# Graph layers on one core: no wait at the turns' ends, masks placed elsewhere between the layers, and idle identity products on TensorE

## The chip, the core and the metric

The kernel runs on one core of one Trainium2 chip. The metric is the device time of one execution in microseconds. Engines are TensorE (PE, with its weight loads as PEld), VectorE (DVE), ScalarE (ACT), GpSimd (POOL) and SyncE (SP, which issues DMAs). They run side by side and wait for one another by semaphores.

## The reference, cut to what matters

Two graph layers over 5000 nodes of 128 features, with an adjacency matrix of 5000 x 5000 zeros and ones:

```python
h = relu(layernorm(x))
adj0 = adj * (y @ y.T);  adj0 = adj0 / max(adj0.sum(1), 1e-12)
x = x + 0.9 * (adj0 @ h) + 0.1 * h0
h = relu(layernorm(x))
Wh = h @ W
e = leaky_relu(Wh @ a1 + (Wh @ a2).T, slope 0.2)
att = softmax(where(adj > 0, e, -9e15))
x = x + relu(att @ Wh)
```

The kernel factors the second layer's softmax. On each side of the kink of the leaky ReLU, exp(f1 + f2) is a product of a row factor and a column factor. So each edge falls into one of two masks (positive or negative sign of f1 + f2), and the layer is two products of a 0/1-like mask with scaled features.

## The kernel before

**First layer** (to about 313 us of the span). The 5000 nodes are 40 units of 125 rows, ten groups of four. TensorE merges adjacency and class codes (line 497), ScalarE turns that into an edge mask (line 697), VectorE picks out the edges of the same class (line 1039), and TensorE sums neighbours (line 513). Each group then gets its layer norm, its transposes (line 522) and its projection by W (line 529).

**Between the layers** (about 313 to 380 us). The last group's tail runs alone:

- `stage_a` on ScalarE (line 668) copies out the last sums and raises `staged`; the layer norm of the last group follows on VectorE and ScalarE; then four transposes on TensorE (`transpose_h`, line 522), a ReLU copy on ScalarE (line 677), four float32 projections on TensorE (`project`, line 529) and a copy out of PSUM on ScalarE (`collect`, line 683).
- VectorE then finds two maxima over all partitions: `pm_set` (line 1141), a transpose of 2 columns on TensorE (line 554), a reduction (line 1143), a small product on TensorE (line 557), a copy (line 1146). `sm` is derived from these. ScalarE takes exponentials of it (lines 813 and 814, `bd_set`), VectorE scales them (lines 1160 and 1161).
- Features are scaled group by group: `scale_features(c)` on VectorE (line 1171, two instructions), a cast on ScalarE (`hi_features`, line 771), the rest on VectorE (`low_features`, line 1179, raises `xm_set`). Group 4 is scaled on ScalarE (line 763). Before `low_features(0)` VectorE also needs the mean of Wh from TensorE (`mean_wh`, line 561, which waits for `hsb`, line 1255), scaled at line 1258.

**Second layer** (about 340 us to the end). Ten turns, one for each group of 500 target nodes. A turn has ten quads of four source tiles. For each quad ScalarE compares f1 with f2 (`compare`, line 739, four instructions in the first turn and three in the others, the fourth then on VectorE at line 1088), VectorE makes the positive mask (`positive`, line 1101) and the negative one (`negative`, line 1109), and TensorE multiplies: 4 target tiles x 4 source tiles x 2 masks = 32 products of 258 columns (line 582). A turn is 320 such products. There are two buffers for comparisons (`C_SLOTS`) and five for masks (`M_SLOTS`); `m_used` tells VectorE that a quad's masks have been read. `tile_done` counts target tiles whose sums are complete, ScalarE evacuates each tile from PSUM (`evacuate`, line 780, two instructions each, raises `evac`), and VectorE and ScalarE finish the group while the next turn runs. In turn q ScalarE reaches `evacuate(q - 1)` after the comparisons of its first three quads.

The order on each engine is the order in which the code is written; nothing reorders it. At a turn's end TensorE waits for its own last product and raises `m_used` by hand, since that product raises `tile_done`:

```python
if c < QUADS - 1:
    last.then_inc(m_used, 1)
else:
    pe.wait_ge(tile_done, q * T + T)
    pe.sem_inc(m_used, 1)
```

After the last turn comes a tail in two parts (`TAIL`: target tiles 0 to 2, then tile 3). On ScalarE it is in the order all four evacuations, `edgeless` (line 789) and `divide` (line 796) of part 0, then of part 1. On VectorE it is lines 1275 to 1284 for each part, then line 1291, and then the output DMA.

Of the kernel before, what the change touches and what calls it, by code (L numbers as in the profile page):

```python
# [88 lines left out]
EARLY_QUADS = 3  # L89
# [10 lines left out]
DEVIATION_AT = 9  # L100
H0_AT = 7
# [55 lines left out]
def graph_layers(nc, x, adj, h0, y, w, a1, a2, out, spill, f1_dram):  # L157
    with ExitStack() as ctx:
# [290 lines left out]
        def _(pe):  # L449
# [92 lines left out]

            pe.wait_ge(mask_set, STEPS)
            pe.wait_ge(wh_out, GROUPS - 1)
            pe.wait_ge(f12_set, 1)
            nc.tensor.transpose(ps[0:EARLY, 2, 0:P], f12[:, 0:EARLY], ident[:]).then_inc(f1t_raw, 1)
            transpose_h(GROUPS - 1, ps[:, 0:2, :])
# [18 lines left out]
            def turn(q, first=False):  # L566
                for c in range(QUADS):
                    if first:
                        pe.wait_ge(xm_set, c + 1)
                    pe.wait_ge(mp_set, q * QUADS + (c + 1))  # L570
                    pe.wait_ge(mn_set, q * QUADS + (c + 1))
                    for t in range(T):
                        if first and c == 0 and t == 1:
                            pe.wait_ge(mw_set, 1)
                        if first and c == 0 and t == T - 1:
                            pe.wait_ge(f1t_set, 2)
                        if c == 0 and not first:
                            pe.wait_ge(evac, q * T + (t + 1 - T))
                        for j in range(T):
                            k = T * c + j  # L580
                            for m, src in enumerate((mpos, mneg)):
                                last = nc.tensor.matmul(  # L582
                                    acc_b[:, t, m, :], src[:, c % M_SLOTS, j * GW + t * RB:j * GW + t * RB + P],
                                    xm[:, k, m].rearrange("p h c -> p (h c)"),
                                    start=(k == 0), stop=(k == NT - 1))
                        if c == QUADS - 1:
                            last.then_inc(tile_done, 1)
                    if c < QUADS - 1:
                        last.then_inc(m_used, 1)
                    else:  # L590
                        pe.wait_ge(tile_done, q * T + T)
                        pe.sem_inc(m_used, 1)

            pe.wait_ge(none_left, 2)
            for q in range(GROUPS):
                turn(q, first=q == 0)

        @block.scalar
        def _(act):
# [132 lines left out]
            def compare(q, c, ks):  # L732
# [9 lines left out]
                last.then_inc(above_act, 1)  # L742
# [10 lines left out]
            collect(GROUPS - 1, ps[:, 2:4, :])  # L753

# [62 lines left out]
            compare(0, 2, range(T))  # L817
            act.wait_ge(f12_set, 2)
            for c in range(GROUPS):
                hi_features(c)  # L820
                if c == 0:
                    act.wait_ge(row_set, 2)
                    nc.scalar.activation(ac, ac, ACT.Exp).then_inc(ac_set, 1)
                    nc.scalar.activation(cc, cc, ACT.Exp).then_inc(ac_set, 1)
                elif c + 2 < QUADS:
                    compare(0, c + 2, range(T))
# [8 lines left out]
        def _(dve):  # L835
# [305 lines left out]
            nc.vector.tensor_reduce(pm[:, 1:2], top, AX.X, ALU.max).then_inc(pm_set, 1)  # L1141
            dve.wait_ge(pm_raw, 1)
            chain(nc.vector.tensor_reduce(gt, ps[0:2, 4, 0:P], AX.X, ALU.max))
            nc.vector.tensor_scalar(dg, ident[0:2, 0:2], gt, None, ALU.mult).then_inc(dg_set, 1)
            dve.wait_ge(gm_raw, 1)
# [12 lines left out]
            positive(0, 2)  # L1158
# [97 lines left out]
            negative(0, 2)  # L1256
# [59 lines left out]
```

## Time and profile before

| what | value |
|---|---|
| time, median of 3 runs | 715.73 us (715.26 to 716.4) |
| profiled execution, own time | 715.84 us |
| span of the profiled execution | 713.9 us |
| TensorE matmul busy | 651.1 us (91%) |
| VectorE busy | 466.5 us (65%) |
| ScalarE busy | 502.2 us (70%) |
| TensorE busy from 313 to 337 us | about 4.7 us |

The span is what the profiler recorded; the execution's own time is 1.94 us more. Busy shares are averages over stages with different limits, so the stages are read one by one: the stretch between the layers from 313 to 380 us, a turn's end, and the tail.

### The profile page before, as it was taken

What the parts mean: (1) busy time and instruction counts of PE and PEld (TensorE: products, weight loads), DVE (VectorE), ACT (ScalarE), POOL (GpSimd) and SP (SyncE); (2) the same over time, 40 slices, a digit from 0 to 9 for tenths busy, and PEclk for the clock granted to TensorE, in tenths of its full rate; (3) what the DMA queues carried; (4) which work ended last, traced back from release to release, by engine and by line L of the source; (5) the groups of instructions that cost most, each with busy time, mean ns of one, the idle gap of its engine ahead of it and who ended that gap; (6) DMA issues with size and microseconds to landing.
All of it is one profiled execution on the core that took longest, in us unless ns stands there. A gap on an engine that the chain in (4) does not pass through costs nothing.

```text
span 713.9 us, 15831 instructions
## 1 busy us (share of the span) xinstructions
PE 651.1 (91%) x6530; PEld 573.0 (80%) x6530; DVE 466.5 (65%) x1054; ACT 502.2 (70%) x813; POOL 119.0 (17%) x182
## 2 busy tenths in 40 slices
PE   0589999999999999952999999999999999999994
PEld 0469899999998899942787888888888888888884
DVE  6667686676676765866798756565656565647452
ACT  3698787877877787755879585757576766666633
POOL 3907014435353442000000000000000000000000
PEclk9999999999999999995899999999999999999998
DMA  9999999999999999611022404040420000000000
GB/s 185 112 108 144 169 144 182 167 146 167 160 163 167 145 127 112 74 30 44 1 70 92 158 2 159 2 159 1 158 61 16 1 16 1 15 2 16 1 15 15
DMA packets 36827, 62.57 MB, mean 88 GB/s; under 512 B 9919, under 2 KB 30321, under 8 KB 35476
## 3 DMA queue, kind: packets, MB, share of 16 engines
q0 software_dynamic: 12800, 25.01, 35.0%
q1 hardware_dynamic: 22918, 36.00, 14.8%
q8 instruction: 52, 0.85, 0.5%
q10 hardware_dynamic: 1038, 0.56, 0.4%
q14 instruction: 19, 0.16, 0.1%
HBM read 121.15 MB, written 15.40 MB: 191 GB/s over the span
## 4 chain that ended last, share of the span: by engine, by line
PE 74%; DMA 9%; DVE 8%; ACT 6%; issue 2%; POOL 0%; ACTq 0%; DVEq 0%
PE ps L582 45%; PE ps L513 18%; PE ps L497 9%; DMA arena<-in_adj_dram 4%; DMA arena<-in_L_gnn_h_dram 2%; ACT arena L739 2%; ACT mask L697 1%; DMA arena<-class_code 1%; DVE arena L1179 1%; PE ps L529 1%; DVE arena L1171 1%; ACT arena L649 1%; DMA class_code<-mask 1%; DVE stage L1171 1%; DVE arena L1101 1%
## 5 line engine op out<-in xcount | busy, mean ns | idle before, releaser
L582 PE MATMUL ps<-arena 128*128 128x258 f16 x3200 | 361.3, 274 | 5.5 <-PE ps L582 2.4
L582 PEld LDWEIGHTS ps<-arena 128*128 128x128 fp8e5 x3200 | 312.0, 98 | 54.9 <-issue 7.8
L697 ACT ACTIVATE mask<-ps 128x1000 fp8e5<-128x1000 f32 x200 | 199.0, 1008 | 44.9 <-PE ps L497 43.1
L513 PE MATMUL ps<-arena 128*128 128x257 f16 x1600 | 210.2, 274 | 1.8 <-DVE arena L1039 1.5
L739 ACT ACTIVATE arena<-arena 128x500 fp8e5<-128x500 f32 x310 | 192.4, 700 | 14.4 <-DVE arena L1101 14.4
L1039 DVE TENSOR_SCALAR arena<-mask 128x1000 fp8e5<-128x1000 uint8 x200 | 138.8, 695 | 79.4 <-ACT mask L697 76.5
L513 PEld LDWEIGHTS ps<-arena 128*128 128x128 fp8e5 x1600 | 147.7, 97 | 20.6 <-DVE arena L1039 2.4
L1101 DVE SCALAR_TENSOR_TENSOR arena<-mask,const,arena 128x500 int32<-128x500 int32 x100 | 73.9, 739 | 121.8 <-ACT arena L739 68.9
L497 PE MATMUL ps<-arena 128*128 128x125 fp8e5 x1400 | 107.1, 220 | 11.6 <-DMA arena<-class_code 6.8
L423 POOL DMA_DIRECT2D arena<-in_adj_dram x140 | 93.7, 676 | 118.0 <-PE ps L497 107.1
L497 PEld LDWEIGHTS ps<-arena 128*128 128x128 fp8e5 x1400 | 92.2, 99 | 18.5 <-DMA arena<-class_code 6.9
L780 ACT ACTIVATE stage<-ps,arena 128x258 f32<-128x258 f32 x40 | 19.0, 475 | 87.9 <-PE ps L582 87.0
L1109 DVE SCALAR_TENSOR_TENSOR arena<-mask,const,arena 128x500 int32<-128x500 int32 x100 | 73.8, 738 | 2.2
L1088 DVE TENSOR_SCALAR arena<-arena 128x500 fp8e5<-128x500 f32 x90 | 42.5, 472 | 0.2 <-DVE arena L1179 0.2
L796 ACT ACTIVATE stage<-stage,rec 128x128 f32<-128x128 f32 x40 | 12.9, 391 | 11.3 <-DVE stage L1219 10.1
L780 ACT ACTIVATE arena<-ps,arena 128x258 f32<-128x258 f32 x40 | 18.7, 468 | 0.0
L430 POOL TENSOR_TENSOR arena<-arena 128x512 f32<-128x512 f32 x5 | 6.4, 1273 | 56.9 <-ACT arena L668 56.9
L672 ACT ACTIVATE inv<-mv,const 128x4 f32<-128x4 f32 x10 | 3.0, 298 | 17.5 <-DVE mv L986 17.5
L924 DVE TENSOR_SCALAR arena<-xs,mv,inv 128x128 f32<-128x128 f32 x52 | 15.2, 340 | 0.0
L497 PE MATMUL ps<-arena,mask 128*128 128x125 fp8e5 x200 | 15.1, 218 | 0.0
L522 PE MATMUL ps<-ident,arena 128*128 128x128 f32 x40 | 6.6, 290 | 8.7 <-DVE arena L924 8.7
L497 PEld LDWEIGHTS ps<-arena,mask 128*128 128x128 fp8e5 x200 | 13.0, 98 | 0.9 <-ACT mask L697 0.2
(143 smaller groups left out, 287.9 us busy)
## 6 DMA issues: line engine op xcount, KB each, us to landing
mask_spill<-mask SPq DMA_DIRECT2D x20, 625.0 KB, 10.3
mask<-mask_spill SPq DMA_DIRECT2D x5, 2500.0 KB, 9.8
arena<-in_adj_dram POOLq DMA_DIRECT2D x35, 327.7 KB, 23.8
arena<-in_adj_dram POOLq DMA_DIRECT2D x35, 219.2 KB, 21.8
arena<-f_row SPq DMA_DIRECT2D x10, 250.0 KB, 6.3
xs<-in_x_dram SPq DMA_DIRECT2D x9, 256.0 KB, 5.9
arena<-in_L_gnn_h_dram SPq DMA_DIRECT2D x9, 256.0 KB
out_dram<-xs SPq DMA_DIRECT2D x10, 224.0 KB
```

The costliest lines, as they stand in the source:

```text
L423: pool.dma_start(block_of(u)[lo:hi, c0:c1], adj[u * RB + lo:u * RB + hi, c0:c1]).then_inc(landed(u)[0][piece], 16)
L497: last = nc.tensor.matmul(banks[:, i // 4, i % 4 * RB:(i % 4 + 1) * RB], block_of(u)[:, c:c + P], pick[:, g % 2, t * RB:(t + 1) * RB], sta ...
L513: last = nc.tensor.matmul(acc_a(u), gbuf[:, s % 4, i, :], hm[:, k, 0:F + F1], start=(k == 0), stop=(k == NT - 1))
L582: last = nc.tensor.matmul(acc_b[:, t, m, :], src[:, c % M_SLOTS, j * GW + t * RB:j * GW + t * RB + P], xm[:, k, m].rearrange("p h c -> p ( ...
L697: nc.scalar.activation(mask[:, g % HALF, o * KS:(o + 1) * KS, t * RB:(t + 1) * RB].rearrange("p (b k) c -> p b k c", b=2), banks_of(("octe ...
L739: last = nc.scalar.activation(above[:, c % C_SLOTS, j, :], f1b[:, q % HALF * GW:(q % HALF + 1) * GW], ACT.Relu, bias=sf2[:, k:k + 1], scal ...
L780: last = nc.scalar.activation(raw[m][:, t].rearrange("p h c -> p (h c)"), acc_b[:, t, m, :], ACT.Copy, scale=factor[:, dsn(g4 + t, 1)])
L924: last = nc.vector.tensor_scalar(dst[:, t, :], one(xs, k), mv[:, dsn(k, 1), 0], inv[:, dsn(k, 1)], ALU.subtract, ALU.mult)
L1039: nc.vector.tensor_scalar(gbuf[:, s % 4, :, 0:RB], mask[:, g % HALF, o * KS:(o + 1) * KS, t * RB:(t + 1) * RB].bitcast(U8), float(SAME_COD ...
L1088: last = nc.vector.tensor_scalar(above[:, c % C_SLOTS, j, :], f1b[:, q % HALF * GW:(q % HALF + 1) * GW], nf2[:, k:k + 1], 2.0, ALU.is_gt, ...
L1101: nc.vector.scalar_tensor_tensor(mpos[:, c % M_SLOTS, 0:QUAD_W].bitcast(I32), edges(q, c), edge_bits.bitcast(I32), above[:, c % C_SLOTS].r ...
L1109: nc.vector.scalar_tensor_tensor(mneg[:, c % M_SLOTS, 0:QUAD_W].bitcast(I32), edges(q, c), edge_bits.bitcast(I32), mpos[:, c % M_SLOTS, 0: ...
```

## The change

There are five edits.

1. At the end of a turn TensorE neither waits nor raises `m_used`; VectorE waits for `tile_done` itself where the mask buffer was last read by quad 9 of a turn.
2. In the last turn the last four quads (`LAST_QUADS`) are multiplied target tile by target tile, so tile 0 is complete 96 products before the end, tile 1 64 and tile 2 32 products before.
3. Between the layers the comparison of quad 2 and half of that of quad 3 stand on ScalarE right behind `collect`, ahead of the exponentials; the masks of quad 2 stand on VectorE in the two waits for TensorE inside the maximum.
4. In the loop over the feature groups the masks of quad c + 1 (not c + 2) follow `scale_features(c + 1)`, and the second half of the comparison of quad 3 follows `hi_features(1)`.
5. TensorE multiplies the identity by itself, 32 times after `stage_a` of the last unit and 16 times before `mean_wh`, into a PSUM bank that nobody reads.

```diff
+KEEP = (32, 16)
+LAST_QUADS = 4
+            def keep_going(n):
+                for i in range(n):
+                    nc.tensor.matmul(ps[:, 7, 0:P], ident[:], ident[:], start=True, stop=True)
...
+            pe.wait_ge(staged, UNITS)
+            keep_going(KEEP[0])
             transpose_h(GROUPS - 1, ps[:, 0:2, :])
...
+            keep_going(KEEP[1])
             mean_wh()
...
+                together = QUADS if q < GROUPS - 1 else QUADS - LAST_QUADS
...
+                    if c >= together:
+                        continue
...
                     if c < QUADS - 1:
                         last.then_inc(m_used, 1)
-                    else:
-                        pe.wait_ge(tile_done, q * T + T)
-                        pe.sem_inc(m_used, 1)
+                for t in range(T):
+                    for c in range(together, QUADS):
+                        scatter(t, c)
...
                 if n >= M_SLOTS:
-                    dve.wait_ge(m_used, n - M_SLOTS + 1)
+                    before, b = (n - M_SLOTS) // QUADS, (n - M_SLOTS) % QUADS
+                    if b == QUADS - 1:
+                        dve.wait_ge(tile_done, (before + 1) * T)
+                    else:
+                        dve.wait_ge(m_used, before * (QUADS - 1) + b + 1)
...
                 low_features(c)
                 scale_features(c + 1)
-                if c + 2 < QUADS:
-                    positive(0, c + 2)
-                    negative(0, c + 2)
+                if 3 <= c + 1 < QUADS:
+                    positive(0, c + 1)
+                    negative(0, c + 1)
```

VectorE around the scaling of the first features, before the change (L1101 is the positive mask of quad 2, L1109 its negative mask, L1160 and L1161 the scaled exponentials, L1171 the first scaled features, L1258 the scaled mean, L1179 `low_features(0)`):

```order
L1157 TENSOR_SCALAR arena<-arena 128x40
L1101 SCALAR_TENSOR_TENSOR arena<-mask,const,arena 128x500
L1160 TENSOR_SCALAR arena<-arena 128x40
L1161 TENSOR_SCALAR arena<-arena 128x40
L1171 TENSOR_TENSOR stage<-arena 128x4x129 x2
L1253 TENSOR_REDUCE arena<-arena 128x1
L1254 TENSOR_SCALAR arena<-arena 128x1
L1255 TENSOR_SCALAR arena<-ident,arena 128x128
L1109 SCALAR_TENSOR_TENSOR arena<-mask,const,arena 128x500
L1258 TENSOR_SCALAR arena<-ps,arena 128x128
```

The same engine in the changed kernel, where the maximum is found (line 1165 was 1141, 1168 was 1143, 1169 was 1144 and 1172 was 1146; 1125 and 1133 are the two masks):

```order
L1165 TENSOR_REDUCE arena<-arena 128x1
L1125 SCALAR_TENSOR_TENSOR arena<-mask,const,arena 128x500
L1168 TENSOR_REDUCE arena<-ps 2x1
L1169 TENSOR_SCALAR arena<-ident,arena 2x2
L1133 SCALAR_TENSOR_TENSOR arena<-mask,const,arena 128x500
L1172 COPY arena<-ps 128x2
```

The masks of quad 2 moved from the stretch of the scaled exponentials and the mean up into the two waits of the maximum, so that nothing but small steps stands between line 1172 and the first scaled features.

ScalarE from the projection's copy (line 683) to the first casts, before (L739 is the comparison, L813 to L824 the exponentials and a copy, L771 the cast):

```order
L739 ACTIVATE arena<-arena 128x500 x4
L683 COPY arena<-ps 128x4x130
L813 ACTIVATE arena<-arena 128x40
L814 ACTIVATE arena<-arena 128x40
L816 COPY arena<-ps 4x128
L739 ACTIVATE arena<-arena 128x500 x4
L771 CAST arena<-stage 128x4x2x129
L823 ACTIVATE arena<-arena 128x40
L824 ACTIVATE arena<-arena 128x40
L771 CAST arena<-arena 128x4x2x129
```

And in the changed kernel (756 is the comparison, 700 the copy, 833 to 839 the exponentials and the copy, 791 the cast):

```order
L756 ACTIVATE arena<-arena 128x500 x4
L700 COPY arena<-ps 128x4x130
L756 ACTIVATE arena<-arena 128x500 x6
L833 ACTIVATE arena<-arena 128x40
L834 ACTIVATE arena<-arena 128x40
L836 COPY arena<-ps 4x128
L838 ACTIVATE arena<-arena 128x40
L839 ACTIVATE arena<-arena 128x40
L791 CAST arena<-stage 128x4x2x129
L791 CAST arena<-arena 128x4x2x129
```

Six comparison instructions now stand between the copy and the exponentials, and none between the exponentials and the first cast.

TensorE from the last transposed column of f1 to the second layer in the changed kernel (523 was 522, 530 was 529, 559 was 551, 562 was 554, 565 was 557, 569 was 561, 580 was 582; 547 is the identity product):

```order
L552 MATMUL ps<-ident,arena 36x128
L547 MATMUL ps<-ident 128x128 x32
L523 MATMUL ps<-ident,arena 128x128 x4
L530 MATMUL ps<-wx,arena 128x130 x4
L559 MATMUL ps<-ident,arena 4x128
L562 MATMUL ps<-ident,arena 2x128
L565 MATMUL ps<-arena 128x2
L547 MATMUL ps<-ident 128x128 x16
L569 MATMUL ps<-wx,arena 128x128
L580 MATMUL ps<-arena 128x258 x3200
```

The two rows of L547 are new; the others stand in the order that they had.

## Rows read from the trace of the kernel before

**Rows 1.** The page's chain that ended last, shares by line.

```profile
PE ps L582 45%; PE ps L513 18%; PE ps L497 9%; DMA arena<-in_adj_dram 4%; DMA arena<-in_L_gnn_h_dram 2%; ACT arena L739 2%; ACT mask L697 1%; DMA arena<-class_code 1%; DVE arena L1179 1%; PE ps L529 1%; DVE arena L1171 1%; ACT arena L649 1%; DMA class_code<-mask 1%; DVE stage L1171 1%; DVE arena L1101 1%
```

**Rows 2.** Timeline, TensorE, between layers: start, length, instruction, count, idle before and releaser.

```profile
321.84 1.11 PE L522 MATMUL ps<-ident,arena 128*128 128x128 f32 x4 [8.68 <-DVE arena L924]
323.73 2.07 PE L529 MATMUL ps<-wx,arena 128*128 128x130 f32 x8 [0.78 <-ACT arena L677]
327.75 0.38 PE L551 MATMUL ps<-ident,arena 128*4 128x128 f32 x1 [1.94 <-DVE arena L1118]
...
330.02 0.56 PE L557 MATMUL ps<-arena 2*128 2x2 f32 x2 [0.72 <-DVE arena L1144]
337.21 0.79 PE L561 MATMUL ps<-wx,arena 128*128 128x128 f32 x2 [6.64 <-DVE arena L1255]
339.64 39.29 PE L582 MATMUL ps<-arena 128*128 128x258 f16 x320 [1.63 <-issue]
380.16 2.05 PE L582 MATMUL ps<-arena 128*128 128x258 f16 x17 [1.23 <-ACT arena L780]
```

**Rows 3.** Stretches: length, busy time of five engines, granted clock, DMA share, GB/s.

```profile
317.00:318.00 1.00, 0.00 (x0) 0.00 (x0) 0.87 (x4) 0.00 (x0) 0.00 (x0) 0.83 0.40 113
...
344.00:345.00 1.00, 1.00 (x7) 0.68 (x6) 1.00 (x2) 0.90 (x2) 0.00 (x0) 0.51 0.00 0
```

**Rows 4.** Timeline, TensorE, earlier float32 projections at the full granted clock.

```profile
309.35 1.06 PE L529 MATMUL ps<-wx,arena 128*128 128x130 f32 x8
310.24 1.93 PE L513 MATMUL ps<-arena 128*128 128x257 f16 x16
```

**Rows 5.** Timeline, VectorE and ScalarE, from the projection's copy to the first features.

```profile
325.89 0.57 ACT L683 COPY arena<-ps 128x520 f32<-128x520 f32 x1
...
329.34 0.28 DVE L1143 TENSOR_REDUCE arena<-ps 2x1 f32<-2x128 f32 x1 [0.55 <-PE ps L554]
...
331.05 0.33 ACT L813 ACTIVATE arena<-arena 128x40 f32<-128x40 f32 x1 [4.59 <-DVE arena L1149]
...
331.65 2.51 ACT L739 ACTIVATE arena<-arena 128x500 fp8e5<-128x500 f32 x4
...
334.20 0.74 DVE L1101 SCALAR_TENSOR_TENSOR arena<-mask,const,arena 128x500 int32<-128x500 int32 x1 [2.19 <-ACT arena L739]
334.85 0.24 DVE L1160 TENSOR_SCALAR arena<-arena 128x40 f32<-128x40 f32 x1
...
335.28 1.30 DVE L1171 TENSOR_TENSOR stage<-arena 128x516 f32<-128x516 f32 x2
...
336.67 1.06 ACT L771 CAST arena<-stage 128x1032 f16<-128x1032 f32 x1 [2.50 <-DVE stage L1171]
...
338.05 0.35 DVE L1258 TENSOR_SCALAR arena<-ps,arena 128x128 f32<-128x128 f32 x1 [0.24 <-PE ps L561]
338.31 1.22 DVE L1179 TENSOR_TENSOR arena<-stage,arena 128x1032 f16<-128x1032 f32 x1
```

**Rows 6.** Timeline, VectorE, the last group's features in the first turn.

```profile
373.90 1.23 DVE L1179 TENSOR_TENSOR arena<-arena 128x1032 f16<-128x1032 f32 x1 [1.13 <-ACT arena L771]
```

**Rows 7.** Timeline, a turn's end: the second tile's evacuation, the next turn's first products.

```profile
414.60 0.47 ACT L780 ACTIVATE arena<-ps,arena 128x258 f32<-128x258 f32 x1
...
416.27 1.94 PE L582 MATMUL ps<-arena 128*128 128x258 f16 x16 [0.30 <-PE ps L582]
```

**Rows 8.** TensorE's waits from 400 us on: line, releaser, sum, times, longest.

```profile
PE ps L582 <- PE ps L582: 2.4, 8, 0.3
```

**Rows 9.** Timeline, the last turn: TensorE's products, and VectorE's last mask.

```profile
669.02 35.80 PE L582 MATMUL ps<-arena 128*128 128x258 f16 x320 [0.30 <-PE ps L582]
...
688.39 0.73 DVE L1109 SCALAR_TENSOR_TENSOR arena<-mask,const,arena 128x500 int32<-128x500 int32 x1
```

**Rows 10.** Timeline, the tail: the last evacuation, and ScalarE's first step.

```profile
705.23 0.47 ACT L780 ACTIVATE arena<-ps,arena 128x258 f32<-128x258 f32 x1
...
706.64 0.98 ACT L789 ACTIVATE arena<-arena,den 128x128 f32<-128x128 f32 x3 [0.94 <-DVE den L1277]
```

More of the change, by code:

```diff
@@ L88 @@
 SLOT_W = QUAD_W + 4
-EARLY_QUADS = 3
+LAST_QUADS = 4
 ACT_K = T - 1
@@ L561, in mean_wh, with scatter, turn @@
                 nc.tensor.matmul(ps[:, 2, 0:F], hsb, wx[:, 0:F], start=True, stop=True).then_inc(mean_raw, 1)
+            keep_going(KEEP[1])
             mean_wh()
-            def turn(q, first=False):
+            def scatter(t, c):
+                for j in range(T):
+                    k = T * c + j
+                    for m, src in enumerate((mpos, mneg)):
+                        last = nc.tensor.matmul(
+                            acc_b[:, t, m, :], src[:, c % M_SLOTS, j * GW + t * RB:j * GW + t * RB + P],
+                            xm[:, k, m].rearrange("p h c -> p (h c)"),
+                            start=(k == 0), stop=(k == NT - 1))
+                if c == QUADS - 1:
+                    last.then_inc(tile_done, 1)
+                return last
+            def turn(q):
+                together = QUADS if q < GROUPS - 1 else QUADS - LAST_QUADS
                 for c in range(QUADS):
-                    if first:
+                    if q == 0:
                         pe.wait_ge(xm_set, c + 1)
@@ L571, in turn @@
                     pe.wait_ge(mn_set, q * QUADS + (c + 1))
+                    if c >= together:
+                        continue
                     for t in range(T):
-                        if first and c == 0 and t == 1:
+                        if q == 0 and c == 0 and t == 1:
                             pe.wait_ge(mw_set, 1)
-                        if first and c == 0 and t == T - 1:
+                        if q == 0 and c == 0 and t == T - 1:
                             pe.wait_ge(f1t_set, 2)
-                        if c == 0 and not first:
+                        if c == 0 and q:
                             pe.wait_ge(evac, q * T + (t + 1 - T))
[L579 to L587, printed above, removed]
+                        last = scatter(t, c)
                     if c < QUADS - 1:
                         last.then_inc(m_used, 1)
-                    else:
-                        pe.wait_ge(tile_done, q * T + T)
-                        pe.sem_inc(m_used, 1)
+                for t in range(T):
+                    for c in range(together, QUADS):
+                        scatter(t, c)
             pe.wait_ge(none_left, 2)
             for q in range(GROUPS):
-                turn(q, first=q == 0)
+                turn(q)
         @block.scalar
@@ L730, in _, with compare @@
             nc.scalar.copy(f1t[0][0:EARLY, :], ps[0:EARLY, 2, 0:P]).then_inc(f1t_set, 1)
-            def compare(q, c, ks):
+            def compare(q, c, ks, last_ks=True):
                 n = q * QUADS + c
@@ L741, in compare @@
                                                 bias=sf2[:, k:k + 1], scale=SIGN_SCALE, saturate=False)
-                last.then_inc(above_act, 1)
+                if last_ks:
+                    last.then_inc(above_act, 1)
             deviation(GROUPS - 1)
@@ L753, in _ @@
             collect(GROUPS - 1, ps[:, 2:4, :])
+            compare(0, 2, range(T))
+            compare(0, 3, range(2), last_ks=False)
             def hi_features(c):
@@ L816, in _ @@
             nc.scalar.copy(f1t[1][0:NT - EARLY, :], ps[0:NT - EARLY, 6, 0:P]).then_inc(f1t_set, 1)
-            compare(0, 2, range(T))
+            act.wait_ge(row_set, 2)
+            nc.scalar.activation(ac, ac, ACT.Exp).then_inc(ac_set, 1)
+            nc.scalar.activation(cc, cc, ACT.Exp).then_inc(ac_set, 1)
             act.wait_ge(f12_set, 2)
@@ L820, in _ @@
                 hi_features(c)
[L821 to L825, printed above, removed]
+                if c == 1:
+                    compare(0, 3, range(2, T))
+                if 2 <= c < QUADS - 2:
                     compare(0, c + 2, range(T))
@@ L1141, in _ @@
             nc.vector.tensor_reduce(pm[:, 1:2], top, AX.X, ALU.max).then_inc(pm_set, 1)
+            positive(0, 2)
             dve.wait_ge(pm_raw, 1)
@@ L1144, in _ @@
             nc.vector.tensor_scalar(dg, ident[0:2, 0:2], gt, None, ALU.mult).then_inc(dg_set, 1)
+            negative(0, 2)
             dve.wait_ge(gm_raw, 1)
@@ L1157, in _ @@
             nc.vector.tensor_scalar(cc, sc, SLOPE - 1.0, 0.0, ALU.mult, ALU.min).then_inc(row_set, 1)
-            positive(0, 2)
             dve.wait_ge(bd_set, 2)
@@ L1255, in _ @@
             nc.vector.tensor_scalar(hsb, ident[:], 0.0, hs1, ALU.mult, ALU.add).then_inc(hsb_set, 1)
-            negative(0, 2)
             dve.wait_ge(mean_raw, 1)
```

## The prediction

> **What bounds the kernel now.** I read the page's chain first, then the stretches from 313 to 380 us, then the timelines of the three places that the change touches. The chain says that the second layer's products are 45% of the span [rows 1]. There TensorE runs without a break: 320 products in 35.80 us [rows 9]. Only three things besides these products set the end. The first is the stretch between the layers, where TensorE is nearly idle and VectorE and ScalarE hand one another short steps [rows 2, 5]. The second is the turn's end, where TensorE waits for itself, eight times 0.3 us [rows 8]. The third is the tail behind the last product [rows 10].
>
> Between the layers one more fact matters. The first turn takes 39.29 us instead of 35.80, and still TensorE sits idle 1.23 us before turn 1 until ScalarE has evacuated a tile [rows 2]. So TensorE's pace in the first turn is not its bound. The bound is the loop of scaled features on VectorE and ScalarE, from low_features(0) at 338.31 to low_features(9) at 373.90 [rows 5, 6], with ScalarE's comparisons and evacuation behind it. Whatever moves low_features(0) moves the whole rest by the same amount. Whatever only makes TensorE faster there moves nothing.
>
> **The change part by part.**
>
> *Masks and comparisons between the layers.* ScalarE is idle 4.59 us behind the projection's copy, which starts at 325.89 and lasts 0.57 [rows 5]. The comparison of quad 2 costs 2.51 there, half of that of quad 3 another 1.25; it ends at 326.46 + 3.76 = 330.2, before the exponentials at 331.05. So ScalarE does it for nothing; its cover is that idle time, of which 0.8 is left.
>
> On VectorE the positive mask of quad 2 must wait until 326.46 + 2.51 = 328.97, ends after 0.74, and stands ahead of line 1143, which starts at 329.34 now. The next instruction starts about 0.65 after a mask's start (334.20 to 334.85 [rows 5]), so line 1143 starts at 329.6: a loss of 0.27. The negative mask runs inside the wait for the small product (0.56 us [rows 2]) and its hand-overs, about as long as itself: I take 0, at worst 0.2. So the exponentials start at 331.32.
>
> What is removed is larger. Now VectorE stands 2.19 us for the comparison, then makes the mask, and scales the exponentials at 334.85 and the first features at 335.28 [rows 5]. In the changed kernel nothing stands between the exponentials and this. ScalarE's two exponentials end about 0.55 after 331.32 (the next comparison starts at 331.65 now, 0.6 after 331.05). VectorE's own small steps, which fill the time up to 332.0 now, end at 332.2. Then 0.43 to the first features (334.85 to 335.28): 332.65 instead of 335.28, a gain of 2.63.
>
> From there to low_features(0) it is 3.03 now [rows 5]. In it are the mean on TensorE (0.79 at the half clock), and the cast. At the full clock the mean takes about half, 0.46, so low_features(0) starts 2.70 after the first features, at 335.35. The gain is 2.96 in all, with the clock up, and 2.63 with it down.
>
> *Masks inside the loop.* The number of masks ahead of low_features(9) is the same. The pair goes from the second pass of the loop to the last one, which has a hole of 1.13 us [rows 6]; the hole opens in the second pass instead. I take 0, and 0.3 to either side.
>
> *Identity products.* A float32 product of 130 columns at the full clock takes (310.24 - 309.35) / 4 = 0.22 us [rows 4], with 128 columns 0.219. Thirty-two take 7.0. They start after 321.84 - 8.68 = 313.16 [rows 2], some 0.3 later for the copy that raises `staged`, and end at 320.5, before the transposes at 321.84. The sixteen follow the small product of 330.02, now 330.3, from about 330.65, and end at 334.2. The mean is wanted at 337.21 - 2.63 = 334.6 [rows 2]. At the full clock both groups are hidden. Their cover is 1.3 us and 0.4 us, and thin for the second: at the half clock a product takes 0.44 (2.07 / 4 = 0.52 with the last one's drain [rows 2]).
>
> What the clock does: it was granted in full until 317.8 [rows 3], 4.6 us after the last product ended at 313.16, and it rose just before 345 [rows 3], 5.3 us after the second layer began at 339.64. With 32 products the gap of 8.68 shrinks to 1.3. The longest idle gap left is between the projections, which end at about 323.73 + 0.9 = 324.6 at the full clock, and the next transpose at 327.75 [rows 2]: 3.1 us. That is shorter than the 4.6, so I take the full clock up to the mean.
>
> *Turn ends.* 320 products take 35.80 and 16 take 1.94 [rows 7, 9], so the pitch is 33.86 / 304 = 0.1114 and one product's record is 1.94 - 15 x 0.1114 = 0.27. At a turn's end TensorE starts 0.30 after that record's end, so 0.57 from start to start instead of 0.11. That is a loss of 0.46, eight times [rows 8], 3.7 in all. The ninth boundary, at 380.16, waits for ScalarE and gains nothing. What is late next is the evacuation of tile 0: the second tile's ends at 414.60 + 0.47 = 415.07, the first one's 0.85 earlier, and the next turn would start at 415.8. It is hidden by 1.6 us. The lower bound of the gain is the idle time shown, 8 x 0.30 = 2.4.
>
> For the same loss the Trainium skill ("TensorE: Matmul & The Clock Gate", "Single matmul latency" and "Back-to-back issue gap") gives (398 + N) / 2.4 ns alone and N / 2.4 + 2.5 in a row. With N = 258 that is 273 and 110 ns, an estimate of 0.16 per end and 1.3 in all. The trace agrees with both durations, but has 0.30 more for the way through the semaphore, so by the Trainium skill the sum would be 2.4 us less, and the row decides.
>
> *The last turn by tiles.* The products are the same. All masks must be there before the last four quads: VectorE's last ends at 688.39 + 0.73 = 689.1, and six quads end at 669.02 + 192 x 0.1114 = 690.4 [rows 9]. Hidden by 1.3. In the tail, tiles 0 to 2 are now complete 3.6 us before the end, so VectorE's first part is done early. ScalarE's first step waited for it until 706.64 [rows 10]. It now waits only for the last evacuation, whose next instruction can start at about 705.23 + 0.44 = 705.67. The gain is 0.97, and the rest of the tail keeps its length.
>
> **Sum.** 2.96 + 3.7 + 0.97 = 7.6. The profiled execution took 715.84, 0.11 above the median of the runs. 715.84 - 7.6 = 708.2; on the median 708.1.
>
> **The rivals.**
>
> *A. The forecast*, 708.1, with 706.4 to 709.4 for its unknowns (0.3 in the loop, 0.3 at the maximum, 1.3 at the turns' ends).
>
> *B. The clock falls between the two groups.* Between 321 and 330 us TensorE still does only short work: about 0.9 for the projections and at most 0.56 for each later step [rows 2]. If that isn't enough, the sixteen run at 0.44 each from 330.65 to 337.6. The mean and its scaling then end 0.79 + 0.26 later, low_features(0) starts at 338.7, 0.4 later than now, and 0.4 - 4.7 gives 711.5. If the clock rises 5.3 us into them, as at 345, they end at 336.9, and it is 710.4. For it speaks how sparse the work is; against it that no gap is as long as the one before the fall.
>
> *C. Only the idle time shown is saved at turn ends*, 2.4: 709.4. Or the next turn still waits for something there, and it is 711.8. Against it: no wait but this one stands in the rows [rows 8].
>
> *D. Slower: identity products that don't overlap.* All write the same PSUM columns. If each waits until the one ahead has drained, two records of 0.27 make 0.55. Thirty-two end at 331, 9.3 after the transposes' time now, the sixteen add 8.8 instead of 3.5, low_features(0) comes some 10 us late, and the time is about 721. It decides from about 0.43 us for a product, where the delays in both waits eat the whole gain; up to 0.26 (8.3 / 32) the first group is free. Against it: the first layer's products add into the same columns in a row at 0.11 each (16 in 1.93 [rows 4]).
>
> **How the numbers follow.** A 0.60, B 0.22, C 0.10, D 0.05, something unseen 0.03. What a measurement can tell from no change is 0.2%, 1.4 us, so faster means below 714.3. A, B and C lie there, 0.92; I give 0.90. Slower 0.06, mostly D, and 0.04 within. The range takes in A, B and the first half of C: 706.4 to 711.5.
>
> **What would show it.** The clock stays at full from 313 us into the second layer. The 32 end before 321, the 16 before 334.5. low_features(0) starts 3.0 earlier after the last unit's copy, and turn 1 as much. No idle time of TensorE stands at eight turn ends, and a turn takes 35.65 from start to start. From the last product to ScalarE's first tail step it is 0.85, not 1.8. I am wrong if the mean waits behind the identity products, or if a turn's first product waits for an evacuation.

## The result, and the profile after

| | before | after |
|---|---|---|
| time, median | 715.70 us (4 runs) | 709.83 us (4 runs, 708.42 to 710.4) |
| profiled execution, own time | 715.84 us | 709.93 us |
| its span | 713.9 us | 707.8 us |

The ratio of after to before is 0.9917 (95% interval 0.9905 to 0.993): faster by 5.9 us. The forecast was 708.1 with a range of 706.4 to 711.5. So the time lies in the range, but not in the range of its likeliest case (706.4 to 709.4). It lies between the times of rival C (709.4) and of rival B with a clock that rises on the way (710.4). The time alone doesn't tell these two apart; the traces do, and they show B.

The spans differ by 6.1 us. From the two traces this splits into four pieces. The anchor is the start of the transpose of f1's first columns (line 546 before, 552 after), the last thing TensorE does before the stretch between the layers.

| piece | before | after | gain | forecast |
|---|---|---|---|---|
| start to the anchor (first layer, not touched) | 312.89 | 312.44 | 0.45 | 0 |
| anchor to the first product of turn 1 | 67.27 | 66.45 | 0.82 | 2.96 |
| turn 1's first product to the last product's end | 324.66 | 320.98 | 3.7 | 3.7 |
| last product's end to the span's end (spans are given to 0.1) | 9.1 | 7.9 | 1.1 | 0.97 |

The first layer's end came between 311.7 and 312.9 in all kernels run here, with or without the change. The profile of the kernel before has the latest of them all, so 0.45 of the 6.1 us is chance and not the change's doing. Differences of half a microsecond between two kernels are read from the anchor for this reason.

TensorE's timeline of the changed kernel between the layers, which answers [rows 2] (start, length, instruction, count, idle before and its releaser; an identity product is two records):

```profile
312.44 0.27 PE L552 MATMUL ps<-ident,arena 128*36 128x128 f32 x1
313.07 7.41 PE L547 MATMUL ps<-ident 128*128 128x128 f32 x64 [0.35 <-ACT arena L685]
321.39 0.66 PE L523 MATMUL ps<-ident,arena 128*128 128x128 f32 x4 [0.91 <-DVE arena L944]
323.09 1.13 PE L530 MATMUL ps<-wx,arena 128*128 128x130 f32 x8 [1.04 <-ACT arena L694]
327.11 0.37 PE L559 MATMUL ps<-ident,arena 128*4 128x128 f32 x1 [2.89 <-DVE arena L1142]
328.30 0.37 PE L562 MATMUL ps<-ident,arena 128*2 128x128 f32 x1 [0.81 <-DVE arena L1165]
329.61 0.55 PE L565 MATMUL ps<-arena 2*128 2x2 f32 x2 [0.94 <-DVE arena L1169]
330.09 6.72 PE L547 MATMUL ps<-ident 128*128 128x128 f32 x32
336.65 0.39 PE L569 MATMUL ps<-wx,arena 128*128 128x128 f32 x2
338.67 14.63 PE L580 MATMUL ps<-arena 128*128 128x258 f16 x128 [1.63 <-issue]
355.21 22.64 PE L580 MATMUL ps<-arena 128*128 128x258 f16 x192 [1.92 <-DVE arena L1204]
378.89 3.28 PE L580 MATMUL ps<-arena 128*128 128x258 f16 x28 [1.03 <-ACT arena L800]
```

The thirty-two took 7.41 us and were done 0.91 before the transposes (forecast: 7.0 and 1.3). The sixteen took 6.72 instead of 3.5, and the mean (line 569) came behind them at 336.65. VectorE had its input, `hsb`, ready long before, and stood 3.25 us (start, length, instruction, idle before and its releaser):

```profile
331.94 1.30 DVE L1196 TENSOR_TENSOR stage<-arena 128x516 f32<-128x516 f32 x2
...
333.54 0.29 DVE L1280 TENSOR_SCALAR arena<-ident,arena 128x128 f32<-128x128 f32 x1
337.07 0.35 DVE L1282 TENSOR_SCALAR arena<-ps,arena 128x128 f32<-128x128 f32 x1 [3.25 <-PE ps L569]
337.34 1.22 DVE L1204 TENSOR_TENSOR arena<-stage,arena 128x1032 f16<-128x1032 f32 x1
```

The same gap is 0.24 in the kernel before [rows 5]. The cause is the clock. The stretches of the changed kernel, which answer [rows 3] (length, busy time of TensorE, its weight loads, VectorE, ScalarE and GpSimd, granted clock, DMA share, GB/s; a granted clock of 1.00 is the full one, 2.4 GHz, and 0.50 the half one, 1.2 GHz):

```profile
318.00:321.00 3.00, 2.48 (x23) 2.29 (x21) 1.86 (x11) 2.73 (x5) 0.00 (x0) 1.00 0.09 25
321.00:324.00 3.00, 1.57 (x12) 1.36 (x12) 1.83 (x7) 3.00 (x6) 0.00 (x0) 1.00 0.26 75
324.00:328.00 4.00, 0.59 (x3) 0.11 (x2) 3.15 (x10) 4.00 (x8) 0.00 (x0) 0.74 0.35 98
328.00:331.00 3.00, 1.76 (x7) 1.49 (x8) 2.63 (x12) 1.81 (x5) 0.00 (x0) 0.50 0.09 25
331.00:335.00 4.00, 4.00 (x21) 4.00 (x21) 2.69 (x11) 1.76 (x5) 0.00 (x0) 0.50 0.20 56
335.00:337.00 2.00, 2.00 (x13) 1.84 (x12) 0.00 (x0) 0.00 (x0) 0.00 (x0) 0.71 0.06 17
```

The clock fell to half at about 326, in the gap of 2.89 us behind the projections, and rose again at about 336, when the sixteen were nearly done (336.81).

At the turns' ends TensorE's waits are gone. From turn 1 on the 2880 products are one unbroken row, where [rows 7, 8] had eight idle times:

```profile
378.89 320.98 PE L580 MATMUL ps<-arena 128*128 128x258 f16 x2880 [1.03 <-ACT arena L800]
```

In the tail ScalarE's first step (now line 809) follows the last evacuation (line 800) at once, where [rows 10] had 0.94 of idle time:

```profile
700.28 0.47 ACT L800 ACTIVATE arena<-ps,arena 128x258 f32<-128x258 f32 x1
700.63 0.98 ACT L809 ACTIVATE arena<-arena,den 128x128 f32<-128x128 f32 x3
```

### The profile page after: what moved, and what is told of

The parts are those of the page before. It is cut to its first block, busy times and chain, and to the rows that moved or that the text cites. A ratio compares the mean times of both kernels' runs of the same rounds, so it can differ in the third digit from the quotient of the medians.

```text
span 707.8 us, 16013 instructions
## 1 busy us (share of the span) xinstructions
PE 660.6 (93%) x6626; PEld 584.8 (83%) x6626; DVE 466.5 (66%) x1054; ACT 502.6 (71%) x813; POOL 119.6 (17%) x182
## 4 chain that ended last, share of the span: by engine, by line
PE 76%; DMA 11%; ACT 6%; DVE 5%; issue 1%; POOL 1%; ACTq 0%; DVEq 0%
PE ps L580 47%; PE ps L514 18%; PE ps L498 9%; DMA arena<-in_adj_dram 9%; ACT arena L756 2%; ACT mask L714 1%; DMA arena<-class_code 1%; PE ps L547 1%; ACT arena L666 1%; DVE arena L1204 1%; PE ps L530 1%; DMA class_code<-mask 1%; DMA mask<-in_L_gnn_y_dram 1%; ACT arena L791 1%; POOL arena L424 1%
## 5 line engine op out<-in xcount | busy, mean ns | idle before, releaser
L547 PE MATMUL ps<-ident 128*128 128x128 f32 x96 | 14.1, 320 | 0.4 <-ACT arena L685 0.4
L547 PEld LDWEIGHTS ps<-ident 128*128 128x128 f32 x96 | 13.8, 233 | 0.7 <-ACT arena L685 0.6
```

The source lines that it names most:

```text
L547: nc.tensor.matmul(ps[:, 7, 0:P], ident[:], ident[:], start=True, stop=True)
```

## The experiments

Medians beside each other; "anchor" is from the start of line 552 (or what answers it) to turn 1's first product in the profiled execution, "ratio" is to the kernel before on the same chip. The kernel before had a median of 715.32 on chip 13, 715.1 on chip 4 and 715.38 on chip 9, so differences of medians from chip to chip are read together with the traces.

| kernel | chip | median us (lowest to highest) | ratio (95%) | anchor us |
|---|---|---|---|---|
| changed, again beside the others | 9 | 709.16 (708.9 to 709.74) | 0.9911 (0.9896 to 0.9926) | 65.65 |
| 32 and 0 identity products | 13 | 707.83 (707.72 to 707.97) | 0.9893 (0.988 to 0.9906) | 64.07 |
| 0 and 0 | 13 | 707.52 (707.28 to 708.31) | 0.989 (0.9876 to 0.9905) | 64.31 |
| 32 and 8 | 13 | 707.09 (706.58 to 707.92) | 0.9884 (0.9871 to 0.9896) | 64.03 |
| 32 and 16, one gap filled | 13 | 708.83 (706.41 to 709.95) | 0.9903 (0.9888 to 0.9918) | 66.41 |
| 32 and 16, all gaps filled | 9 | 707.06 (706.76 to 707.25) | 0.9879 (0.9862 to 0.9895) | 63.60 |
| 0 and 0, turn's wait back | 4 | 709.4 (709.13 to 709.48) | 0.992 (0.9906 to 0.9935) | 64.31 |
| 0 and 0, wait and raising back | 9 | 711.48 (710.75 to 711.99) | 0.9941 (0.9926 to 0.9956) | 64.33 |
| 0 and 0, last turn by quads | 4 | 708.96 (708.53 to 709.6) | 0.9916 (0.9901 to 0.993) | 64.31 |
| 0 and 0, masks back | 4 | 710.89 (710.32 to 711.55) | 0.9945 (0.9928 to 0.9961) | 67.34 |
| 0 and 0, early evacuation | 4 | 705.92 (705.87 to 706.11) | 0.9873 (0.9858 to 0.9888) | |
| early evacuation, all gaps filled | 9 | 706.64 (705.93 to 707.72) | 0.9876 (0.9861 to 0.989) | |

### The identity products

```diff
-KEEP = (32, 16)
+KEEP = (32, 0)
```

> The sixteen identity products ahead of the mean are left out, the thirty-two stay. Theory (the sixteen ran at the half granted clock, from 330.09 to 336.8, and the mean waited behind them): the mean runs as soon as hsb is there, about 333.9 at 0.8 us, low_features(0) starts near 335.0 instead of 337.34, and the time falls by about 2.3 us, to 707.5; its runs lie closer together than those of the changed kernel (708.4 to 710.4), since the moment of the clock's rise no longer counts. Rival (the sixteen pay, since they bring the second layer up to the full clock): the first turn runs at the half clock until about 341 and the time stays or rises, 709.8 to 712.

Measured 707.83, with all four runs within 0.25 us. The theory holds. The mean runs as soon as `hsb` is there. The second layer starts at the half clock and takes as long as in the kernel before, and turn 1 still starts 2.4 us earlier from the anchor than in the changed kernel. TensorE's timeline, and one stretch:

```profile
329.93 0.55 PE L565 MATMUL ps<-arena 2*128 2x2 f32 x2 [0.94 <-DVE arena L1169]
334.20 0.79 PE L569 MATMUL ps<-wx,arena 128*128 128x128 f32 x2 [3.71 <-DVE arena L1280]
336.62 39.18 PE L580 MATMUL ps<-arena 128*128 128x258 f16 x320 [1.63 <-issue]
376.83 320.98 PE L580 MATMUL ps<-arena 128*128 128x258 f16 x2880 [1.03 <-ACT arena L800]
```

```profile
337.00:340.00 3.00, 3.00 (x15) 2.12 (x14) 1.87 (x3) 2.23 (x3) 0.00 (x0) 0.50 0.00 0
```

So the sixteen products cost about 2 us net, and the higher clock that they bring to the first turn buys nothing. From the second layer's first product to turn 1 it is 40.2 us here and in the changed kernel alike; there TensorE only waits more for VectorE (1.92 us ahead of 355.21).

```diff
-KEEP = (32, 16)
+KEEP = (0, 0)
```

> All identity products are left out. Theory (the transposes and projections behind the thirty-two are covered by ScalarE's two comparisons at either clock, and the first turn is bound by VectorE's and ScalarE's loop): the same as without the sixteen alone, within 0.5 us, so 707.5. Rival (the thirty-two shorten the last group's chain): 1 us or more above the kernel with the thirty-two.

Measured 707.52, from the anchor 0.24 us later than with the thirty-two. The first group is worth nothing that the times can tell. Of the 0.24 us, 0.17 lie at the transposes, which take 1.09 instead of 0.65 at the half clock, so that ScalarE's ReLU copy waits for them a little. The projections behind it, 2.08 instead of 1.79, are covered by ScalarE's comparison.

```diff
-KEEP = (32, 16)
+KEEP = (32, 8)
```

> Eight identity products instead of sixteen ahead of the mean. Theory (a product costs only where the group outlasts the wait for hsb, some 3.7 us from 330.1): 8 x 0.42 = 3.4 us at the half clock fit into it, so the time is that without the group, 707.5 to 707.9. Rival (each product costs, by its count): half of the sixteen's loss stays, about 708.7.

Measured 707.09, a little below what was expected. Eight products cost nothing although they ran at the half clock (3.79 us, 0.47 each), since they end at 333.51, when `hsb` comes (333.46). That the median is 0.4 below the kernel without any isn't shown to be their doing: the anchors are 64.03 and 64.31, and the rest of the difference doesn't lie behind the anchor. TensorE's timeline:

```profile
329.72 3.79 PE L547 MATMUL ps<-ident 128*128 128x128 f32 x16
333.51 0.75 PE L569 MATMUL ps<-wx,arena 128*128 128x128 f32 x2
```

Then the gap in which the clock fell was filled:

```diff
-KEEP = (32, 16)
+KEEP = (32, 16, 12)
...
             project(GROUPS - 1, ps[:, 2:4, :])
+            keep_going(KEEP[2])
             pe.wait_ge(f12_set, 2)
```

> Twelve more identity products stand behind the last projections, in the gap of 2.89 us before the next transpose (about 12 x 0.22 = 2.6 us at the full clock). Theory (the clock fell because TensorE was nearly idle in that gap): the granted clock stays full from 313 us on, the sixteen end by 333.7, the mean takes 0.4, low_features(0) starts near 334.6, and the time is about 707.1, 2.7 below the changed kernel. Rival (the clock falls between 324 and 330 whatever fills this gap): the sixteen run at the half clock again and it is 709.8 or more.

Measured 708.83, but the median hides two groups: 709.56, 709.82 and 709.95, and 706.41, 707.41 and 708.1. The profiled execution (709.82) belongs to the first. Its clock stayed at full through the filled gap and fell later, at about 329, where only short products stand, so the sixteen ran at the half clock again:

```profile
326.00:328.00 2.00, 1.28 (x11) 0.90 (x9) 1.93 (x7) 2.00 (x4) 0.00 (x0) 1.00 0.31 83
328.00:331.00 3.00, 1.55 (x6) 1.38 (x7) 2.64 (x12) 1.80 (x5) 0.00 (x0) 0.73 0.00 0
331.00:333.00 2.00, 2.00 (x11) 2.00 (x11) 1.92 (x8) 0.81 (x5) 0.00 (x0) 0.50 0.00 1
```

So the theory was half right: that one gap is where the clock fell, but not the only place where it can. There is no profile of the fast group. The mean granted clock of its runs is 0.994 to 0.997, and 0.993 in each of the other three, which fits a clock that held longer. It doesn't show it, since in some profiles the clock also falls behind the last product, where it costs nothing but lowers the mean.

Then six more products went behind the next two transposes:

```diff
-KEEP = (32, 16)
+KEEP = (32, 16, 12, 3)
...
             project(GROUPS - 1, ps[:, 2:4, :])
+            keep_going(KEEP[2])
             pe.wait_ge(f12_set, 2)
             nc.tensor.transpose(ps[0:NT - EARLY, 6, 0:P], f1c[:, EARLY:NT], ident[:]).then_inc(f1t_raw, 1)
+            keep_going(KEEP[3])
...
             nc.tensor.transpose(ps[0:2, 4, 0:P], pm, ident[:]).then_inc(pm_raw, 1)
+            keep_going(KEEP[3])
```

> The changed kernel with twelve identity products behind the last projections and three more behind each of the two transposes that follow (each three take 0.66 us in gaps of 0.9 to 1.0), so that TensorE is never idle for over 1.3 us between 313 and 334 us. Theory (the clock falls because the work between the two groups is sparse; filling one gap only moved the fall to about 329 us in four of six runs): the granted clock stays full in every run, the mean is not late, and all runs lie near 706.5 to 707.3. Rival (the clock falls there anyway): runs at 709.5 to 710 remain.

Measured 707.06, all runs within 0.5 us. In the profiled execution the clock was granted in full from 313 us to the last product, the sixteen took 3.84 us, and the mean came at 334.08. TensorE's timeline, and one stretch:

```profile
330.27 3.84 PE L547 MATMUL ps<-ident 128*128 128x128 f32 x32
334.08 0.49 PE L572 MATMUL ps<-wx,arena 128*128 128x128 f32 x2
```

```profile
328.00:331.00 3.00, 2.38 (x19) 2.04 (x19) 2.76 (x12) 2.00 (x5) 0.00 (x0) 1.00 0.09 25
```

With the twelve alone this stretch had a TensorE busy time of 1.55 and a clock of 0.73; the six more are all that differs. The longest idle gap is 1.04 us in both (ahead of the projections), so it isn't the longest gap that decides. Whether the clock held in the three runs without a profile is not shown; their times fit it, though one of them has a mean granted clock of 0.993. From the anchor this kernel is 0.7 us better than the one without identity products (63.60 against 64.31), and the two medians are 0.5 apart with overlapping intervals. That is all that a full clock is worth here.

Last, the changed kernel itself on the same chip:

> The changed kernel as it is, on this chip beside the others. Theory (the sixteen identity products run at the half clock): 709.5 to 710, 2.0 to 2.5 above the kernel without them. If its runs lie near 707.5 here, the clock's phase differs from chip to chip and the loss is a matter of chance.

Measured 709.16, at the half clock again, which came at about 328 here and not at 326; the sixteen took 5.93 us and the mean came at 336.11. The loss is there on this chip too: 2.1 us against the kernel with all gaps filled beside it, and 1.6, a little less than expected, against the one without identity products on the other chip.

### The turns' ends

```diff
                     if c < QUADS - 1:
                         last.then_inc(m_used, 1)
+                    else:
+                        pe.wait_ge(tile_done, q * T + T)
```

> Made from the kernel without identity products (707.5), with TensorE's wait for its own last product at the turns' ends put back and nothing else. Theory (0.46 us from start to start at each of eight ends): 3.7 us more, 711.2, with eight idle times of 0.3 us in TensorE's waits. Rival (only the idle time shown counts, since the drain of the last product is paid anyway): 2.4 more, 709.9.

Measured 709.4, 1.9 us above the kernel without it: neither 3.7 nor 2.4. The 2880 products from turn 1 on took 322.84 us instead of 320.98, 0.23 for each of eight ends. The first row is the kernel without the wait, the second the one with it (an idle time this short makes no row of its own):

```profile
376.73 320.98 PE L580 MATMUL ps<-arena 128*128 128x258 f16 x2880 [1.03 <-ACT arena L800]
376.56 322.84 PE L580 MATMUL ps<-arena 128*128 128x258 f16 x2880 [1.03 <-ACT arena L802]
```

The wait alone is half of what was lost. What is still missing against the kernel before is TensorE's own raising of `m_used`, and with it VectorE's wait for it:

```diff
+                    else:
+                        pe.wait_ge(tile_done, q * T + T)
+                        pe.sem_inc(m_used, 1)
...
-                    before, b = (n - M_SLOTS) // QUADS, (n - M_SLOTS) % QUADS
-                    if b == QUADS - 1:
-                        dve.wait_ge(tile_done, (before + 1) * T)
-                    else:
-                        dve.wait_ge(m_used, before * (QUADS - 1) + b + 1)
+                    dve.wait_ge(m_used, n - M_SLOTS + 1)
```

> Made from the kernel without identity products (707.5), with both lines of the turn's end put back as they were before the change: TensorE's wait and its own raising of m_used, and VectorE's wait for m_used. With the wait alone it was 1.9 us. Theory (half of the loss is the drain, the other half is the separate instruction that raises m_used behind it): 3.7 us more, 711.2, ten turns' products taking 324.7 us from turn 1 on instead of 321.0. Rival (the loss is the drain alone, and the rest of the gain came from elsewhere): 709.4 as with the wait alone.

Measured 711.48, 4.0 above; from turn 1's first product at 376.05 to the last one's end at 700.71 it is 324.66 us, 3.7 above, as in the kernel before. The eight idle times are back, and the last of TensorE's rows shows the length of a turn that the prediction used:

```profile
664.91 35.80 PE L580 MATMUL ps<-arena 128*128 128x258 f16 x320 [0.30 <-PE ps L580]
```

So the 0.46 us of a turn's end were two things of the same size: TensorE's wait for its last product, and the separate instruction behind it that raises `m_used`. VectorE's wait was put back in the same run, but the eight idle times are TensorE's waits for itself, so the time isn't lost there.

### The last turn, the masks

```diff
-LAST_QUADS = 4
+LAST_QUADS = 0
```

> Made from the kernel without identity products (707.5), with the last turn's last four quads in the order of the other turns. Theory (ScalarE's first step of the tail waits for VectorE again, not for the last evacuation alone): 1.0 us more, 708.5. Rival (the tail is set by what comes behind, so the order is worth nothing): 707.5.

Measured 708.96, 1.4 above. In the trace the tail is 8.96 us from the last product's end (376.86 + 320.98 = 697.84) to the span's end at 706.8. It is 7.99 in the kernel it was made from, so the order is worth about 1.0. ScalarE's first step shows the same: it starts 1.41 after the start of the last evacuation instead of 0.36. The two profiled executions are 1.04 apart; that the medians are 1.44 apart, on two chips, isn't explained by the traces. ScalarE waits for VectorE again:

```profile
698.25 0.47 ACT L800 ACTIVATE arena<-ps,arena 128x258 f32<-128x258 f32 x1
...
699.66 0.99 ACT L809 ACTIVATE arena<-arena,den 128x128 f32<-128x128 f32 x3 [0.94 <-DVE den L1301]
```

The masks and comparisons were put back where they had been, edits 3 and 4 together (ScalarE's comparison of quad 2 behind the exponentials, VectorE's masks of quad 2 at the scaled exponentials and at the mean, the masks of quad c + 2 in the loop). With them go ScalarE's two exponentials of the row factors (lines 838 and 839), which stand ahead of the first cast in the changed kernel though the list of its edits does not name them. The lines of ScalarE's loop are left out here:

```diff
-            compare(0, 2, range(T))
-            compare(0, 3, range(2), last_ks=False)
...
+            compare(0, 2, range(T))
             act.wait_ge(f12_set, 2)
...
-            positive(0, 2)
             dve.wait_ge(pm_raw, 1)
...
-            negative(0, 2)
             dve.wait_ge(gm_raw, 1)
...
+            positive(0, 2)
             dve.wait_ge(bd_set, 2)
...
+            negative(0, 2)
             dve.wait_ge(mean_raw, 1)
...
-                if 3 <= c + 1 < QUADS:
-                    positive(0, c + 1)
-                    negative(0, c + 1)
+                if c + 2 < QUADS:
+                    positive(0, c + 2)
+                    negative(0, c + 2)
```

> Made from the kernel without identity products (707.5), with the comparisons and masks between the layers where they stood before the change. Theory (VectorE's wait for quad 2's comparison and its mask go out of the chain to the first features): low_features(0) comes 2.6 us later and the time is 710.1 to 710.5. Rival (the loop over the feature groups absorbs it, since its passes have holes): 708.5 or less.

Measured 710.89, 3.4 above; from the anchor 67.34, 3.0 above and the same as in the kernel before (67.27). VectorE's wait of 2.19 us [rows 5] is there again:

```profile
333.54 0.74 DVE L1123 SCALAR_TENSOR_TENSOR arena<-mask,const,arena 128x500 int32<-128x500 int32 x1 [2.18 <-ACT arena L756]
```

So edits 3 and 4 together are worth 3.0 us, a little more than expected, and nothing of it is absorbed by the loop. How much comes ahead of the loop is read from the first transposes and `low_features(0)`, first without and then with the old places:

```profile
321.46 1.09 PE L523 MATMUL ps<-ident,arena 128*128 128x128 f32 x4 [8.76 <-DVE arena L944]
335.19 1.23 DVE L1204 TENSOR_TENSOR arena<-stage,arena 128x1032 f16<-128x1032 f32 x1
```

```profile
321.21 1.08 PE L523 MATMUL ps<-ident,arena 128*128 128x128 f32 x4 [8.77 <-DVE arena L942]
337.66 1.22 DVE L1201 TENSOR_TENSOR arena<-stage,arena 128x1032 f16<-128x1032 f32 x1
```

It is 13.73 against 16.45, so 2.7 of the 3.0 us come ahead of the loop and 0.3 in it.

### A faster kernel

TensorE still waits 1.03 us ahead of turn 1, for an evacuation to which ScalarE comes late.

```diff
                     compare(q, c, range(ACT_K))
-                    if c == 2:
+                    if c == (1 if q == 1 else 2):
                         act.wait_ge(ac_set, 2)
                         evacuate(q - 1)
```

> Made from the kernel without identity products (707.5): in turn 1 ScalarE evacuates the first turn's tiles behind the comparisons of two quads instead of three. Theory (turn 1 starts 1.03 us late only because ScalarE comes late to tile 0): TensorE's idle time there goes to 0 to 0.1, turn 1 starts about 1.3 us earlier (the idle time and the drain), and the time is 706.2 to 706.5. Rival (the third quad's comparison, now 3.2 us later, makes its masks late): a new wait of TensorE at turn 1's third quad, 707.5 or more.

Measured 705.92, 1.6 below the kernel it was made from and 3.9 below the changed kernel, and a little below what was expected. There is no idle time ahead of turn 1, and from the anchor (311.93) to the last product's end it is 384.10 us instead of 385.29. So 1.2 of the 1.6 us are the edit's; the rest isn't behind the anchor. From the last wait of the first turn on, for group 4's features, TensorE shows no idle time up to the end:

```profile
336.05 15.86 PE L580 MATMUL ps<-arena 128*128 128x258 f16 x128 [1.63 <-issue]
352.58 343.45 PE L580 MATMUL ps<-arena 128*128 128x258 f16 x3072 [0.68 <-DVE arena L1204]
```

Last, this edit with all gaps filled as above:

> Both together: the early evacuation in turn 1 and all gaps filled, in search of the fastest. With the evacuation out of the way, TensorE's pace in the first turn comes nearer to its bound. Theory (the clock held, the mean 0.4 us shorter): 0.4 to 0.8 below the early evacuation alone (705.9), 705.1 to 705.5. Rival (the clock falls in some runs): a spread of 2 us or more, up to 708.5.

Measured 706.64, with runs from 705.93 to 707.72. The theory's gain isn't there in the median. The profiled execution, at the full clock from 313 us to the last product, is 0.73 us shorter from the anchor to the last product's end (383.37 against 384.10), but its first layer ended 0.7 later. The mean granted clock of the slowest run was 0.991, of the other three 0.995 to 0.997, which would fit a fall of the clock in it; there is no profile of it. By their ratios to the kernel before (0.9873 and 0.9876) the two can't be told apart. The early evacuation without identity products is the one to take: its median is no higher, its runs lie within 0.24 us instead of 1.8, and it has no products to place.

## Why the prediction was right or wrong

- **The turns' ends: right**, 3.7 of 3.7. The step from start to start (0.46) was the right one, not the idle time alone (2.4, rival C). It wasn't seen that this is two costs: the 0.30 us of idle time was put down to the way through the semaphore, and most of it is the separate instruction that raises `m_used`. As for the durations that the Trainium skill gives ("TensorE: Matmul & The Clock Gate", "Single matmul latency" and "Back-to-back issue gap"), the estimate from them was 0.16 per end; the wait alone measured 0.23 and the whole end 0.46, so the measurement decides.
- **The tail: right**, 0.97 forecast and about 1.0 (0.97 from the spans, 1.05 from ScalarE's first step) between the two kernels that differ in this alone.
- **Masks and comparisons: right in mechanism, a little short in size.** Forecast 2.63 at the half clock and 0 in the loop; measured 3.0 at the half clock, 2.7 of it ahead of the loop. The other 0.3 came in the loop, where the forecast had 0 with 0.3 to either side. With the clock held as well (all gaps filled) the whole stretch took 63.60 instead of 67.27, a gain of 3.67 where the sum had 2.96.
- **The clock: wrong.** The step that failed is "I take the full clock up to the mean", and its reason: that the longest gap left, 3.1 us, is shorter than the 4.6 us of idle time ahead of the fall in the kernel before. (By [rows 3] it is 4.5: a clock of 0.83 from 317 to 318 puts the fall at 317.7.) In the changed kernel the clock fell 1.7 us after the projections ended (324.22 to about 326). The 4.5 was one value of many. Seven of the kernels profiled have the same long gap without products ahead of the transposes, and there the clock fell from 2.0 us (at 314.7, without identity products) to 4.8 us (at 316.8, wait and raising back) behind the last product's end. Here are the stretches of these two:

```profile
314.00:315.00 1.00, 0.00 (x0) 0.00 (x0) 0.93 (x5) 0.00 (x0) 0.16 (x1) 0.85 0.06 16
316.00:317.00 1.00, 0.00 (x0) 0.00 (x0) 0.85 (x5) 0.00 (x0) 0.00 (x0) 0.91 0.39 70
```

Nor was the gap itself what counted: with 32 and 0 products the clock fell at 323.7, during the projections and ahead of that gap. So the second group's cover of 0.4 us became a delay of 2.8 us at the mean and of 2.4 at turn 1 (against 32 and 0). Of the 2.96 us between the layers 0.82 was left, and of the 7.6 of the sum 6.1, with 0.45 of these from the first layer, by chance.
- **Rival B: right**, in mechanism and, with a clock that rises midway, nearly in size. It put the end of the sixteen at 336.9 and the time at 710.4; they ended at 336.8, and it was 709.83. When the clock rises is not fixed either: about 6.1 us after the sixteen began here, and 4.4 when this kernel ran again.
- **Rival D: no.** An identity product took 0.23 us at the full clock (32 in 7.41) and 0.47 at the half clock (8 in 3.79), all into the same PSUM columns.
- **What bounds the first turn: right.** At the half clock it took 39.18 us and at the full one it held waits of 1.9 us instead, and turn 1 started where the feature loop and ScalarE let it. The products that were to keep the clock up could not pay by that.

## What to carry to other kernels

Work that is put into a wait to keep the clock up is free only if it fits into the wait at the half clock as well: eight products fitted and cost nothing, sixteen cost 2 us. Before adding it, look at whether TensorE sets the end in the stretch that follows; here VectorE and ScalarE did, and a full clock was worth 0.5 us in the medians and 0.7 in the traces. And a wait of an engine for its own last result is best handed to the engine that needs to know: both the wait and the separate instruction that passes the news on went away.

## What the runs showed of the hardware

- The granted clock fell at different times for the same work: with 32 products ahead and the gaps behind them left, at about 324, 326, 327 and 328 us in four profiles. Behind the same long idle gap it fell from 2.0 to 4.8 us after the last product.
- The length of the longest gap didn't foretell the fall. It was 1.04 us both in the profile with one gap filled, where the clock fell at about 329, and in the one with all gaps filled, where it stayed at full. In the latter it also stayed there through gaps of 1.63 and 1.91 us ahead of the second layer and within its first turn.
- A wait of TensorE for its own last product cost 0.23 us, and a separate instruction behind it that raises a semaphore another 0.23.
